# Two graph layers on one core: the bias product of each output chunk as one product of 96 stacked fp32r rows

### What does this kernel compute?

```python
h  = relu(layernorm(x))
x1 = x + A_norm @ h @ W.T            # A_norm: adj scaled by degree^-0.5 on both sides
h2 = relu(layernorm(x1))
node  = h2 @ W1                      # [4096, 16]
mixed = sum_k node[:, k] * (h2 @ W2[k])
out   = x1 + relu(adj @ mixed + node @ b)     # b is [16, 128]
```

### Which lines change?

The bias matrix is loaded three times into rows 0, 32 and 64 of a zeroed buffer, and becomes `b_three`: high, high, low. The weight matrix W1 stands three times in the stationary matrix of `nodes`, at columns 0, 32 and 64, so that the transposed node weights come out three times in the PSUM bank, in rows 0, 32 and 64. ScalarE copies all 96 rows as fp32r, and VectorE then turns rows 32 to 63 into the low part. The bias product is then one fp32r product over 96 rows: high by high, high by low, low by high in one. ScalarE's copy moves ahead of its last products of the group, VectorE has a new operation at the end of a group, and the next transposes wait for that one.

```diff
+    ROOM = 32
+    STACK = [h * ROOM for h in range(3)]
+    LOW = slice(ROOM, 2 * ROOM)
+    B_LOW = slice(2 * ROOM, 3 * ROOM)
...
-        node_t = prop_t[0:K, :]
+        node_three = sb("node_three", [P, N], F32R)[0:3 * ROOM, :]
...
-            act.dma_start(bs[:, :], b).then_inc(s_w, 16)
-            act.wait_ge(s_const, 7)
+            act.wait_ge(s_const, 8)
+            for r in STACK:
+                act.dma_start(b_raw[r:r + K, :], b).then_inc(s_w, 16)
...
-            for dst in (w1_hi, w1_both):
-                nc.scalar.activation(dst[:, 0:K], w1_raw[:, :], ACT.Copy).then_inc(s_w1, 1)
+            for dst in [w1_hi[:, r:r + K] for r in STACK] + [w1_both[:, 0:K]]:
+                nc.scalar.activation(dst, w1_raw[:, :], ACT.Copy).then_inc(s_w1, 1)
+            nc.scalar.activation(b_three[:, :], b_raw[:, :], ACT.Copy).then_inc(s_b, 1)
...
-                nc.scalar.activation(node_t[:, bass.ds(g * CH, CH)], ps_node_t[0:K, :], ACT.Copy).then_inc(s_node_t, 1)
+                nc.scalar.activation(node_three[:, bass.ds(g * CH, CH)], ps_node_t[0:3 * ROOM, :],
+                                     ACT.Copy).then_inc(s_node_t, 1)
...
-                products(g, par, 3, first)
                 if more > 0:
                     copy_node_t(g + 1)
+                products(g, par, 3, first)
...
-            for dst in (w1_lo[:, 0:K], w1_both[:, K:2 * K]):
+            for dst in [w1_lo[:, r:r + K] for r in STACK] + [w1_both[:, K:2 * K]]:
                 nc.vector.tensor_tensor(dst, w1_raw[:, :], w1_hi[:, 0:K].bitcast(F32),
                                         ALU.subtract).then_inc(s_w1_lo, 1)
+            dve.wait_ge(s_b, 1)
+            nc.vector.tensor_tensor(b_three[B_LOW, :], b_raw[B_LOW, :], b_three[B_LOW, :].bitcast(F32),
+                                    ALU.subtract).then_inc(s_b_lo, 1)
...
+            def node_low(g):
+                dve.wait_ge(s_node_t, g + 1)
+                mine = node_three[LOW, bass.ds(g * CH, CH)]
+                nc.vector.tensor_tensor(mine, ps_node_t[LOW, :], mine.bitcast(F32), ALU.subtract).then_inc(s_node_lo, 1)
...
                 combine(g, par, 3, step, first)
+                if more > 0:
+                    node_low(g + 1)
...
             def transposes(g, first=False):
                 if not first:
-                    pe.wait_ge(s_node_t, g)
+                    pe.wait_ge(s_node_lo, g)
...
             def open_chunk(c, h):
-                pe.wait_ge(s_node_t, NC)
-                nc.tensor.matmul(out_bank[h][:, :], bs[:, :], node_t[:, bass.ds(c * CH, CH)], start=True, stop=False)
+                pe.wait_ge(s_node_lo, NC)
+                pe.wait_ge(s_b_lo, 1)
+                nc.tensor.matmul(out_bank[h][:, :], b_three[:, :], node_three[:, bass.ds(c * CH, CH)], start=True,
+                                 stop=False)
```

More of the change, by code:

```diff
@@ L103, in two_graph_layers @@
         w1_raw = sb("w1_raw", [P, K])
-        bs = sb("bs", [K, F])
+        b_raw = sb("b_raw", [3 * ROOM, F])
+        b_three = sb("b_three", [3 * ROOM, F], F32R)
         ident = sb("ident", [P, P])
@@ L176, in two_graph_layers @@
             near_r = alloc(early, "near_r", [P, 2 * CH], F32R)
-        prop_t = sb("prop_t", [P, N])
-        node_t = prop_t[0:K, :]
+        with ExitStack() as early:
+            prop_t = alloc(early, "prop_t", [P, N])
+        node_three = sb("node_three", [P, N], F32R)[0:3 * ROOM, :]
         prop_g = sb("prop_g", [P, CH])
@@ L240, in two_graph_layers @@
         s_node_t = sem("node_t_copied")
+        s_node_lo = sem("node_t_low_ready")
+        s_b = sem("bias_high_ready")
+        s_b_lo = sem("bias_low_ready")
         s_prod = sem("mix_products_ready")
@@ L483, in _ @@
             nc.gpsimd.memset(w1_lo[:, K:P].bitcast(F32), 0.0).then_inc(s_const, 1)
+            nc.gpsimd.memset(b_raw[:, :], 0.0).then_inc(s_const, 1)
             nc.gpsimd.memset(ones[:, :], 1.0).then_inc(s_const, 1)
             nc.gpsimd.memset(ident[:, :], 0.0).then_inc(s_const, 1)
-            pool.wait_ge(s_const, 6)
+            pool.wait_ge(s_const, 7)
             nc.gpsimd.affine_select(out=ident[:, :], in_=ident[:, :], compare_op=ALU.not_equal, fill=1.0, base=0,
@@ L558, in _ @@
                     std_x(1)
-            act.wait_ge(s_w, 48)
-            for dst in (w1_hi, w1_both):
-                nc.scalar.activation(dst[:, 0:K], w1_raw[:, :], ACT.Copy).then_inc(s_w1, 1)
+            act.wait_ge(s_w, 80)
+            for dst in [w1_hi[:, r:r + K] for r in STACK] + [w1_both[:, 0:K]]:
+                nc.scalar.activation(dst, w1_raw[:, :], ACT.Copy).then_inc(s_w1, 1)
+            nc.scalar.activation(b_three[:, :], b_raw[:, :], ACT.Copy).then_inc(s_b, 1)
             def features_high(q):
@@ L696, in _ @@
                 half_high_part(n)
-            act.wait_ge(s_w, 64)
+            act.wait_ge(s_w, 96)
             act.wait_ge(s_half, halves_of(NM - 1)[1])
@@ L892, in split_w2 @@
                                             ALU.subtract).then_inc(s_w2_lo, 1)
-            dve.wait_ge(s_w1, 2)
-            for dst in (w1_lo[:, 0:K], w1_both[:, K:2 * K]):
+            dve.wait_ge(s_w1, len(STACK) + 1)
+            for dst in [w1_lo[:, r:r + K] for r in STACK] + [w1_both[:, K:2 * K]]:
                 nc.vector.tensor_tensor(dst, w1_raw[:, :], w1_hi[:, 0:K].bitcast(F32),
                                         ALU.subtract).then_inc(s_w1_lo, 1)
+            dve.wait_ge(s_b, 1)
+            nc.vector.tensor_tensor(b_three[B_LOW, :], b_raw[B_LOW, :], b_three[B_LOW, :].bitcast(F32),
+                                    ALU.subtract).then_inc(s_b_lo, 1)
             def features_low(q):
@@ L1036, in _ @@
             copy_node(0, 0)
+            node_low(0)
             group(0, 0, v, first=True)
@@ L1072, in _ @@
         def _(pe):
-            pe.wait_ge(s_const, 7)
+            pe.wait_ge(s_const, 8)
             def row_sums(q):
@@ L1086, in y_product @@
                 else:
-                    pe.wait_ge(s_w, 48)
+                    pe.wait_ge(s_w, 80)
                 pe.wait_ge(s_pg, g + 1)
@@ L1244, in _ @@
                     transposes(0, first=True)
-            pe.wait_ge(s_w1_lo, 2)
+            pe.wait_ge(s_w1_lo, len(STACK) + 1)
             last_chunk(0, FIRST)
```

### What does the profiler show before the change?

One profiled execution on the slowest core, in us unless ns is written; L12 is line 12 of the kernel. 1 busy time (PEld: TensorE's weight loads), 2 busy tenths in 40 slices (PEclk: granted clock), 3 DMA queues, 4 the chain that ended last, 5 costly groups with the idle time before them and its releaser, 6 DMA issues.

```text
span 590.6 us, 6640 instructions
## 1 busy us (share of the span) xinstructions
PE 535.5 (91%) x1996; PEld 356.2 (60%) x1996; DVE 442.5 (75%) x777; ACT 301.7 (51%) x514; POOL 99.8 (17%) x115
## 2 busy tenths in 40 slices
PE   0951986999999999999999998999999999999997
PEld 0321433444444675777776676866777787787775
DVE  2557776989879666856778888679787787877885
ACT  3353304030113528365577677685666666666663
POOL 0000000000000000035456566787000000000000
PEclk9976798999999999999999999899999999999999
DMA  8999999999868976600000000018999999999931
GB/s 355 393 409 407 392 399 419 391 410 378 302 228 290 314 250 214 214 0 2 0 2 1 2 0 2 0 59 282 357 364 351 385 353 352 386 349 381 348 123 35
DMA packets 62476, 146.19 MB, mean 248 GB/s; under 512 B 2656, under 2 KB 8944, under 8 KB 59888
## 3 DMA queue, kind: packets, MB, share of 16 engines
q1 hardware_dynamic: 57376, 142.62, 65.3%
q10 hardware_dynamic: 5072, 3.23, 1.9%
HBM read 143.74 MB, written 2.10 MB: 247 GB/s over the span
## 4 chain that ended last, share of the span: by engine, by line
PE 76%; DVE 7%; DMA 6%; SPq 5%; ACT 3%; issue 2%; DVEq 0%; ACTq 0%
PE ps L1126 20%; PE ps L1193 19%; PE ps L1199 10%; PE ps L1095 5%; PE ps L1097 5%; PE ps L1096 5%; DMA strips<-adj_t 5%; PE ps L1178 4%; SPq L401 4%; DVE accs L993 2%; PE ps L1235 2%; DVE adj_lo L1003 2%; PE ps L1185 1%; DMA slots<-adj 1%; PE ps L1090 1%
## 5 line engine op out<-in xcount | busy, mean ns | idle before, releaser
L1003 DVE TENSOR_TENSOR adj_lo<-units,adj_hi 128x2048 fp32r<-128x2048 f32 x64 | 149.1, 2333 | 37.1 <-ACT adj_hi L664 37.1
L664 ACT ACTIVATE adj_hi<-units 128x2048 fp32r<-128x2048 f32 x64 | 122.8, 1921 | 61.9 <-PE ps L1199 61.9
L1126 PE MATMUL ps<-strips,feat 128*128 128x512 f32 x248 | 119.4, 630 | 23.6 <-ACT feat L544 23.0
L1193 PE MATMUL ps<-adj_hi,mixed_hi 128*128 128x512 f32 x256 | 101.5, 396 | 1.2 <-ACT adj_hi L664 1.2
L1126 PEld LDWEIGHTS ps<-strips,feat 128*128 128x128 f32 x248 | 49.7, 203 | 86.4 <-issue 76.9
L1193 PE MATMUL ps<-adj_hi,mixed_lo 128*128 128x512 f32 x256 | 99.9, 390 | 0.0
L496 POOL TENSOR_TENSOR accs<-accs,prods 128x512 f32<-128x512 f32 x32 | 45.3, 1415 | 303.7 <-DVE accs L993 303.3
L653 ACT ACTIVATE prods<-ps,node 128x128 f32<-128x128 f32 x256 | 69.7, 384 | 34.9 <-PE ps L1097 29.2
L1199 PE MATMUL ps<-adj_lo,mixed_hi 128*128 128x512 f32 x256 | 70.8, 398 | 1.4 <-DVE adj_lo L1003 1.4
L1095 PE MATMUL ps<-w_hi,h_hi 128*128 128x512 f32 x128 | 54.4, 425 | 5.0 <-DVE accs L993 5.0
L1193 PEld LDWEIGHTS ps<-adj_hi,mixed_hi 128*128 128x128 f32 x256 | 48.1, 188 | 17.4 <-issue 6.1
(11 more groups left out here) (118 smaller groups left out, 631.9 us busy)
## 6 DMA issues: line engine op xcount, KB each, us to landing
units<-adj_t SPq DMA_DIRECT2D x64, 1024.0 KB, 6.4
slots<-adj_t SPq DMA_DIRECT2D x25, 1024.0 KB, 12.0
slots<-adj SPq DMA_DIRECT2D x4, 2048.0 KB, 17.2
strips<-adj_t SPq DMA_DIRECT2D x5, 1280.0 KB, 17.4
strips<-adj_t SPq DMA_DIRECT2D x4, 1536.0 KB, 18.4
strips<-adj_t SPq DMA_DIRECT2D x3, 1792.0 KB, 13.4
strips<-adj_t SPq DMA_DIRECT2D x4, 1024.0 KB, 12.7
strips<-adj_t SPq DMA_DIRECT2D x8, 512.0 KB, 4.5
```

The source lines that it names most:

```text
L664: nc.scalar.activation(adj_hi[u % 2][:, :], unit[u], ACT.Copy).then_inc(s_hi, 1)
L1003: nc.vector.tensor_tensor(adj_lo[u % 2][:, :], unit[u], adj_hi[u % 2][:, :].bitcast(F32), ALU.subtract).then_inc(s_lo, 1)
L1126: ins = nc.tensor.matmul(total[c][:, :], feat[:, k, :], chunk_of(k, c), start=k == 0, stop=False)
L1193: nc.tensor.matmul(out_bank[h][:, :], m, adj_hi[u % 2][:, j * CH:(j + 1) * CH], start=False, stop=False)
```

### What were the times without the change?

| what | value |
|---|---|
| median of 3 runs (lowest to highest) | 592.84 us (592.0 to 593.92) |
| the profiled execution's own time / its span | 592.41 us / 590.6 us |
| busy: TensorE, VectorE, ScalarE | 535.5, 442.5, 301.7 us |
| share of the chain that ended last: PE, DVE, DMA, ACT | 76%, 7%, 6%, 3% |
| L1185, the bias product, in that chain | 1% |
| bias product, L1185 | 16 records in 8 pairs, first at 389.4 us, last at 562.4 us |
| ScalarE's copy of the node weights, L642, 16x512 | 8 times, 569 ns each |
| DMA share of time and rate, 450 to 520 us | 1.01, 364 GB/s |
| TensorE's granted clock, 450 to 520 us | 1.00 |

### Did it help?

Faster: a run takes 1.3% less time than it did.

| | before | after |
|---|---|---|
| median (lowest to highest) | 593.03 us (592.0 to 593.92), 4 runs | 584.37 us (583.62 to 585.86), 4 runs |
| ratio, 95% interval | | 0.9871 [0.9853, 0.9888] |
| the profiled execution / its span | 592.41 / 590.6 us | 584.86 / 583.1 us |
| busy: TensorE, VectorE, ScalarE | 535.5, 442.5, 301.7 us | 529.4, 447.3, 302.9 us |
| mean granted TensorE clock | 0.974 | 0.974 |

The kernel is faster by 1.3% (interval 1.1 to 1.5%), which is 7.6 us of 593.03 us; the medians are 8.7 us apart.

What follows compares the result with a forecast made beforehand. The prediction took TensorE to set the pace in the second propagation, with the bias product in line at chunk borders. Terms -7.4 - 0.5 + 2.7 + 0.5 = -4.7 us gave 588.1 us, range 585.3 to 591.3.

Steps and rivals of the forecast that it cites:

- seven borders: Chunk borders: the bias product stands in line on TensorE; each border gives about 1.0 to 1.1 us, about 7.4 us in all.
- 16 or 96 rows cost the same: Bias product on TensorE: one fp32r product costs about 0.23 us, whether it has 16 rows or 96.
- the mixing stage's price: Mixing stage: VectorE's new operation counts in full in later groups, 2.7 us, plus 0.5 us for ScalarE's copy.
- ScalarE's earlier copy: Mixing stage: the copy, not longer, only earlier, holds up a group's last products by up to 0.57 us; 0.5 us in all.
- TensorE's total wait for VectorE: Later mixing groups: TensorE waits 5.0 us in all for VectorE's combination, so the new operation counts in full there, 2.7 us.
- The term of the first chunk: Eighth bias product, in the last group of the mixing stage and on the chain too: 0.5 us of gain.
- The strongest way to end slower: Groups lengthen by over 1 us, TensorE's clock lowers more often, chunks become DMA-bound: 595 us; slower 0.04.
- The small extra copies of the start: Start of the kernel: the extra small copies hide behind the adjacency's transfers.

### Why the direction was right and the size too small

**The main cause: the bias product stood in line on TensorE at each chunk border, and it now costs 1.00 us less there.** The kernel became faster by 1.3%, 7.6 us, and of the 7.5 us between the two profiled spans 6.97 us are the seven chunks behind the first: six periods (bias product to bias product) of 22.79 us and not 23.79 us, and the last chunk with 0.94 us less. In these chunks nothing took this back: TensorE's low-part products waited 1.2 us in all for VectorE, 1.4 us before. The forecast was 7.4 us for seven borders, read from 2.12 us at a border against 0.91 us for the same step inside a chunk, with 0.23 us taken for the new product; it was 0.4 us too high.

**The same 1.00 us has two parts, and the forecast had only named one.** It took the product's cost for its mode and said that 16 or 96 rows cost the same. With 96 rows in plain fp32 a chunk took 23.40 us, with 16 rows in fp32r 23.16 us. So 0.61 us are the mode and 0.39 us the rows: around a product of 16 rows TensorE's weight loads did not run ahead, at its own load and at the next one, and with 96 rows they did. The sum came out since the distance at the border holds both and the change removes both; that is luck, for the mode alone was worth 0.61 us and not 1.0 us. The late loads can be seen in the kernel before as well: the load and the product of line 1185 start together at 538.05 us, and the next load starts with its product at 539.10 us, after 0.76 us in which none ran (the loads alone):

```profile
538.05 0.29 PEld L1185 LDWEIGHTS ps<-prop_t,bs 16*128 16x128 f32 x2 [0.36 <-issue]
539.10 0.19 PEld L1193 LDWEIGHTS ps<-adj_hi,mixed_hi 128*128 128x128 f32 x1 [0.76 <-issue]
```

The Trainium skill, "TensorEngine Tiling (Array Packing)", section "Tiling Modes", says that a change between row tilings (32, 64 or 128 rows) drains TensorE. The trace shows loads that did not overlap, 0.37 to 0.39 us for the way in and out together, which would fit. Whether 16 rows count as such a tiling no run here shows.

**The step that failed is the mixing stage's price.** The mixing stage is measured from the first to the eighth group's node weights. The forecast added 3.2 us there: four operations of 0.68 us on VectorE, 2.7 us, and 0.5 us for ScalarE's earlier copy. Measured was 1.2 us less, 124.61 us and not 125.84 us. With VectorE's new operation left out of the changed kernel the stage took 124.59 us, so all seven cost nothing there. With ScalarE's copy put back behind the last products, six of seven groups kept their times, and the seventh was 1.4 us shorter, at a higher clock. With the copy moved in the kernel before, the stage stayed at 125.85 us and the time at a ratio of 1.0007. TensorE's total wait for VectorE, 5.0 us, was read as a sign that VectorE was full in those groups. But VectorE waited as well: 7.9 us in 338 to 389 us of the kernel before for TensorE's products, in 9 places. Each of the two engines waits for the other in turn, and an operation of 0.68 us that falls on such a wait cost nothing here. The rows show it in a late group: in the kernel before VectorE waits 2.31 us ahead of a combination; in the kernel after its new operation has run 4.6 us earlier, and ahead of the same combination it still waits 1.71 us.

```profile
373.19 1.12 DVE L993 SCALAR_TENSOR_TENSOR accs<-ps,node,prods 128x128 f32<-128x128 f32 x4 [2.31 <-PE ps L1097]
```

```profile
366.82 0.68 DVE L996 TENSOR_TENSOR node_three<-ps,node_three 32x512 f32 x1
...
371.40 1.13 DVE L1017 SCALAR_TENSOR_TENSOR accs<-ps,node,prods 128x128 f32<-128x128 f32 x4 [1.71 <-PE ps L1124]
```

**Where the mixing stage's 1.2 us came from is known to the row, not to its first cause.** The fifth of the seven distances between the groups' node weights fell from 19.20 to 17.92 us; the others sum to 0.05 us. In it a small operation of VectorE on two SBUF operands took 1.26 us before and 0.15 us after. Before, GpSimd's operation began 0.04 us ahead of it, after, 0.02 us behind it. Before, the one of VectorE and then the one of GpSimd:

```profile
329.48 1.26 DVE L788 SCALAR_TENSOR_TENSOR ln<-tmp 128x4 f32<-128x4 f32 x1
```

```profile
329.44 1.28 POOL L507 TENSOR_TENSOR mixed_lo<-sums,mixed_hi 128x512 f32 x1
```

After:

```profile
328.72 0.15 DVE L804 SCALAR_TENSOR_TENSOR ln<-tmp 128x4 f32<-128x4 f32 x1
```

```profile
328.74 1.29 POOL L520 TENSOR_TENSOR mixed_lo<-sums,mixed_hi 128x512 f32 x1
```

It is a race of 60 ns. All six profiled kernels that have the three stacked copies of W1 and the 96-row copy won it, the one without VectorE's new operation too (0.15 us for that operation, 18.05 us for that distance), and the two kernels without them lost it. No run changed this order alone, so that the lost race is what made the distance 1.3 us longer is read from the rows and not shown by an experiment; which part of the change shifts the two by 60 ns was not tried either.

**The first chunk gave back 1.0 us where 0.5 us of gain was expected.** Its bias product is shorter too, but this chunk runs beside the end of the mixture. GpSimd's last operations stand there beside VectorE's low parts of 2.3 us, and where VectorE's had begun first they took some 1.9 to 2.0 us longer each (3.33 and not 1.28 us, 2.66 and not 0.74 us, 2.39 and not 0.46 us). In the kernel before GpSimd's low part of the seventh group began at 396.82 us, ahead of VectorE's at 397.43 us, and took 1.28 us. In the kernel after it began at 395.19 us, behind VectorE's at 394.96 us:

```profile
395.19 3.33 POOL L520 TENSOR_TENSOR mixed_lo<-sums,mixed_hi 128x512 f32 x1
398.49 3.33 POOL L509 TENSOR_TENSOR accs<-accs,prods 128x512 f32<-128x512 f32 x1
401.90 2.66 POOL L511 TENSOR_TENSOR accs<-accs 128x256 f32<-128x256 f32 x1
404.63 2.39 POOL L513 TENSOR_TENSOR sums<-accs 128x128 f32<-128x128 f32 x1
```

So the last sums are ready at 407.0 us, as late as before (404.23 + 2.39 = 406.6 us), though the bias product ahead came 1.6 us earlier (387.79 us and not 389.40 us). ScalarE waits for them ahead of the sixth unit, and TensorE behind ScalarE (timelines of ScalarE and TensorE, after):

```profile
407.15 0.63 ACT L675 ACTIVATE mixed_hi<-sums 128x512 fp32r<-128x512 f32 x1 [3.24 <-POOL sums L513]
```

```profile
409.63 0.50 PE L1222 MATMUL ps<-adj_hi,mixed_hi 128*128 128x512 f32 x1 [1.66 <-ACT adj_hi L680]
```

With that ScalarE step moved behind the sixth unit the first chunk took 28.87 us and not 30.71 us, both waits gone, with GpSimd's operations as slow as ever (3.33, 2.67 and 2.39 us). That shows what held the chunk. With a longer bias product (plain fp32 over 96 rows, or 16 rows in fp32r) GpSimd's low part began first again, by 0.26 and 0.06 us, and took 1.29 us, and the chunk took 29.65 us, as before. So here too a small shift in time decides between two orders of VectorE and GpSimd, and with it over 1 us of the stage.

The Trainium skill, "SBUF — State Buffer", section "SBUF: two separate sides", says that VectorE, with two operands in SBUF, and a GpSimd operation that reads SBUF share a pair of ports which the one that starts first holds to its end while the other is blocked fully. The trace agrees in both directions: 3.33 us for GpSimd behind a VectorE operation of 2.42 us, 1.26 us for VectorE's small operation behind GpSimd's 1.28 us.

Summed up, the forecast had -7.4 us for seven borders, -0.5 us for the first chunk and +3.2 us for the mixing stage, -4.7 us; the spans show -6.97, +1.03 and -1.23 us, and -0.33 us for the rest, -7.5 us. The term of the mixing stage is off by 4.4 us: 3.2 us were counted for operations that cost nothing, and 1.2 us came from the order of VectorE and GpSimd, which the forecast did not have. The term of the first chunk is off by 1.5 us the other way.

**What was named and did not come.** The strongest way to end slower had the DMA bind the chunks and the clock fall more often. No row shows ScalarE waiting for a unit's transfer in the chunks, with 369 GB/s over 400 to 560 us after and 357 GB/s before, and the mean granted clock of the profiles was 0.974 in both. The small extra copies of the start stay within the scatter of the first stage, 252.34 against 252.71 us; a scatter of 3 us between executions leaves open whether they cost some tenths.

**What is open.** The moved ScalarE step shortens its stage by 1.84 us, but the whole times cannot show it beside the first stage's scatter. What sends the 60 ns race in the mixing stage one way or the other is open, and so is why TensorE's clock fell in the last group in seven of eight profiles and not in the eighth.

### What carries over to other kernels?

Price a small product in a full TensorE queue by the distance of the starts around it against the same step elsewhere, and look at whether its weight load runs ahead: few rows and plain fp32 each cost time of their own, and stacking high and low parts in otherwise empty rows removes both. An engine that is waited for is not yet an engine that is full; before adding an operation's length to the sum, look for its own waits in the same stretch. Where two engines slow each other by who starts first, expect a stage to move by 1 us for edits that have nothing to do with it. Where an earlier stage is made shorter, look at the slow engine that runs beside it and at which step waits for its last result: a step in program order ahead of others can turn that gain back into a wait.

### What did the runs show of the hardware?

- Around a product of 16 rows between products of 128 rows the weight load did not overlap, on the way in and out: 0.37 us per place in fp32r, 0.39 us in plain fp32. With 96 rows it overlapped.
- A plain fp32 bias product of 512 columns cost 0.61 us more than one in fp32r at 96 rows.
- GpSimd's operation of 1.28 us took 3.33 us behind a VectorE operation that had begun 0.23 us earlier, and VectorE's of 0.15 us took 1.26 us behind GpSimd's that had begun 0.04 us earlier.
- After TensorE's wait of 2.35 us in a late group of the changed kernel the mean granted clock of the next 5 us was 0.66, in part at the 1.2 GHz level; after a wait of 2.33 us in the kernel with the copy put back it stayed at 1.00, the 2.4 GHz level. 14 products took 4.66 and 3.27 us. What TensorE did ahead of them does not tell the two apart: in the 13 us up to the end of the wait it was busy 10.05 us in both. The other six profiles had waits of 2.33 to 2.37 us at this place, and a mean clock of 0.66 to 0.68 behind them.
